# Decoder layer: two self-attention operations given to GpSimd, and the score shift in two steps

### What does this kernel compute?

```python
def _layernorm(x, axis=-1, eps=1e-05):
    m = jnp.mean(x, axis=axis, keepdims=True)
    v = jnp.var(x, axis=axis, keepdims=True)
    return (x - m) / jnp.sqrt(v + eps)
...
    def _L0_attn_ref(h, w_qc, w_qup, w_k, w_v, g_qnorm, g_knorm, w_gate, b_gate, sink_logit, w_out_group, w_out):
...
        q = (h @ w_qc @ w_qup).reshape(b, t, H, D).transpose(0, 2, 1, 3)
        q = _rmsnorm(_apply_partial_rope(q, cos, sin), g_qnorm)
        k = _rmsnorm(_apply_partial_rope(h @ w_k, cos, sin), g_knorm)
        v = h @ w_v
...
        scores_full = jnp.einsum('bhqd,bkd->bhqk', q, k) * scale
        ps = jax.nn.softmax(jnp.where(tok_sel, scores_full, NEG), -1)
        sel_out = jnp.einsum('bhqk,bkd->bhqd', ps, v)
...
        pw = jax.nn.softmax(jnp.concatenate([jnp.where(sw[None, None], scores_full, NEG), sink], -1), -1)
        sw_out = jnp.einsum('bhqk,bkd->bhqd', pw[..., :t], v)
...
        mixed = g[..., 0:1] * comp_out + g[..., 1:2] * sel_out + g[..., 2:3] * sw_out
...
    x = x + _L0_attn_ref(_layernorm(x, axis=-1), ...)
    x = x + _L0_xattn_ref(_layernorm(x, axis=-1), ctx_1024, ...)
    x = x + _L0_ffn_ref(_layernorm(x, axis=-1), ...)
```

### What does the change do?

- The normalised input of batch b+2 (`a_hn`) is made by GpSimd, right after it has made the reciprocal deviation, and no longer by DVE at step 3. Batches 0 and 1 keep DVE.
- The low part of the keys (`a_KS`) is made by GpSimd for all batches, with a semaphore of its own that PE's key transposes wait for.
- In `dve_shift` the clamped maxima are no longer stored in float32: the clamp writes the float16 high part directly, and one operation clamps (from above only) and subtracts the high part. That is one dependent DVE operation fewer in each of the two shifts of a batch.
- An unused semaphore is dropped.

```diff
--- before.py
+++ after.py
@@ -1197,7 +1197,6 @@
         self.pcs = sb("a_pcs", [P, 2, 2 * H, NB], F32)
         self.pcT = sb("a_pcT", [2 * H * NB, P], F32)
         self.mneg = sb("a_mneg", [P, 2, 4, 2, 2], F32)
-        self.mcl = sb("a_mcl", [P, 2, 4, 2, 2], F32)
         self.mst_all = sb("a_mst", [P, 2, P], F16)
         self.mst = self.mst_all[:, :, 0:4 * H].rearrange("p s (h w a) -> p s h w a", w=2, a=2)
         self.mT = sb("a_mT", [P, 2, k.S], F16)
@@ -1232,6 +1231,7 @@
         self.rope_ready = S("rope_ready", 1)
         self.qn_ready = S("qn_ready", 1)
         self.QShi_ready = S("QShi_ready", 2)
+        self.KSlo_ready = S("KSlo_ready", 1)
         self.QSlo_ready = S("QSlo_ready", 2)
         self.cgT_ps = S("cgT_ps", 1)
         self.CT_ready = S("CT_ready", 1)
@@ -1280,7 +1280,7 @@
         self.kc_step = S("kc_steps", 3)
         self.cg_step = S("cg_steps", 3)
         self.gate_step = S("gate_steps", 8)
-        self.shift_step = S("shift_steps", 3)
+        self.shift_step = S("shift_steps", 2)
         self.tail_step = S("tail_steps", 7)
         self.O, self.LB = k.ps[:, 4, :], k.ps[:, 5, :]
         self.X, self.Y = k.ps[:, 6, :], k.ps[:, 7, :]
@@ -1327,10 +1327,7 @@
                 .then_inc(self.ve_ready.sem, 1)
         if what == "hn":
             dve.wait_ge(self.rstd_ready.sem, self.rstd_ready.value(n, 1))
-            for s in range(2):
-                last = dve.tensor_scalar(self.hn[:, s, :], tile(s), self.mv[:, s, 0:1],
-                                         self.rstd[:, s:s + 1], ALU.subtract, ALU.mult)
-            last.then_inc(self.hn_ready.sem, 1)
+            self.normalise(dve, n)
         if what == "hTlo":
             dve.wait_ge(self.hThi_ready.sem, self.hThi_ready.value(n, 1))
             dve.tensor_tensor(self.hTlo[:, :], self.X[:, 0:k.S], self.hThi[:, :], ALU.subtract)\
@@ -1373,9 +1370,6 @@
         if what == "QSlo":
             for s in range(2):
                 dve.wait_ge(self.QShi_ready.sem, self.QShi_ready.value(n, s + 1))
-                if s == 1:
-                    dve.tensor_tensor(self.KS[:, :, 2:4, :], bc(self.qn[:, :, H, :], 2, 2), self.KS[:, :, 0:2, :],
-                                      ALU.subtract)
                 dve.tensor_tensor(self.QS[:, s, :, 1, :], self.qn[:, s, 0:H, :], self.QS[:, s, :, 0, :],
                                   ALU.subtract).then_inc(self.QSlo_ready.sem, 1)
         if what == "kc":
@@ -1472,6 +1466,7 @@
                 last.then_inc(self.Q_ps.sem, 1)
         if what == "KT":
             pe.wait_ge(self.Q_ready[0].sem, self.Q_ready[0].value(n, 1))
+            pe.wait_ge(self.KSlo_ready.sem, self.KSlo_ready.value(n, 1))
             for s in range(2):
                 for a in range(2):
                     last = pe.transpose(self.X.bitcast(F16)[:, a * k.S + s * P:a * k.S + (s + 1) * P],
@@ -1575,6 +1570,16 @@
         pool.tensor_tensor(self.rstd[:, :], self.ve[:, :], self.k.minus_half[:, 0:2], ALU.pow)\
             .then_inc(self.rstd_ready.sem, 1)
 
+    def normalise(self, eng, n):
+        for s in range(2):
+            last = eng.tensor_scalar(self.hn[:, s, :], self.k.x_all[:, self.k.tile0 + n * 2 + s, :], self.mv[:, s, 0:1],
+                                     self.rstd[:, s:s + 1], ALU.subtract, ALU.mult)
+        last.then_inc(self.hn_ready.sem, 1)
+
+    def pool_normalise(self, pool, n):
+        pool.wait_ge(self.rstd_ready.sem, self.rstd_ready.value(n, 1))
+        self.normalise(pool, n)
+
     def pool_rope(self, pool, n):
 
         k, H = self.k, self.H
@@ -1590,6 +1595,12 @@
         pool.wait_ge(ready.sem, ready.value(n, 1))
         half = self.k.minus_half[:, 0:2 * (heads.stop - heads.start)].rearrange("p (s h) -> p s h", s=2)
         pool.tensor_tensor(self.rq[:, :, heads], self.ms[:, :, heads], half, ALU.pow).then_inc(self.rq_ready.sem, 1)
+
+    def pool_keys_low(self, pool, n):
+
+        pool.wait_ge(self.QShi_ready.sem, self.QShi_ready.value(n, 2))
+        pool.tensor_tensor(self.KS[:, :, 2:4, :], bc(self.qn[:, :, self.H, :], 2, 2), self.KS[:, :, 0:2, :],
+                           ALU.subtract).then_inc(self.KSlo_ready.sem, 1)
 
     def pool_query_norms(self, pool, n):
         self.pool_norms(pool, n, self.msq_ready, slice(0, self.H))
@@ -1633,10 +1644,9 @@
         dve.wait_ge(self.max_done.sem, self.max_done.value(b, 2 * u + 2))
         st, hs = self.shift_steps, slice(4 * u, 4 * u + 4)
         st.start(b * 2 + u)
-        st.done(dve.tensor_scalar(self.mcl[:, u], self.mneg[:, u], CLAMP, -CLAMP, ALU.min, ALU.max))
         m = lambda a: self.mst[:, :, hs, :, a].rearrange("p s h w -> p h w s")
-        st.done(dve.tensor_copy(m(0), self.mcl[:, u]))
-        st.done(dve.tensor_tensor(m(1), self.mcl[:, u], m(0), ALU.subtract))
+        st.done(dve.tensor_scalar(m(0), self.mneg[:, u], CLAMP, -CLAMP, ALU.min, ALU.max))
+        st.done(dve.scalar_tensor_tensor(m(1), self.mneg[:, u], CLAMP, m(0), ALU.min, ALU.subtract))
         parts = lambda a: self.mst[:, :, hs, :, a].rearrange("p s h w -> p w s h")
         dve.tensor_tensor(self.nm[:, par, 0:2, :, hs], parts(0), parts(1), ALU.add).then_inc(self.m_ready.sem, 1)
 
@@ -1981,8 +1991,6 @@
                 if h == 1:
                     self.dve_tail(dve, b, 1 - par, 2)
                 if h == 3:
-                    if ahead:
-                        self.dve_early(dve, st, b + 2, "hn")
                     self.dve_tail(dve, b, 1 - par, 3)
                     if more:
                         self.dve_front(dve, None, b + 1, 1 - par, "kc")
@@ -2058,6 +2066,7 @@
         self.pool_rope(pool, 0)
         self.pool_query_norms(pool, 0)
         self.pool_key_norms(pool, 0)
+        self.pool_keys_low(pool, 0)
         self.k.self_pool_windows(pool)
         self.k.self_pool_select(pool)
         pool.memset(self.OT[:, :, :, :], 0.0)
@@ -2067,8 +2076,12 @@
         self.pool_query_norms(pool, 1)
         self.pool_key_norms(pool, 1)
         pool.wait_ge(self.k.cleared, 2)
-        for b in range(0, self.k.B - 2):
+        for b in range(0, self.k.B - 1):
+            self.pool_keys_low(pool, b + 1)
+            if b + 2 == self.k.B:
+                break
             self.pool_rstd(pool, b + 2)
+            self.pool_normalise(pool, b + 2)
             self.pool_rope(pool, b + 2)
             self.pool_query_norms(pool, b + 2)
             self.pool_key_norms(pool, b + 2)
@@ -2345,7 +2358,6 @@
         self.x_weights_loaded = sem("x_weights_loaded")
         self.ctx_loaded = sem("ctx_loaded")
         self.x_split = sem("x_split")
-        self.x_used = sem("x_phase_done")
         self.router = Router(self)
         self.cross = Cross(self)
```

### What did one profiled run look like?

How to read it: one execution, slowest core, us unless ns; L and a number is a source line. 1 busy time by engine, 2 the same in 40 slices (tenths; PEclk the granted TensorE clock), 3 DMA queues, 4 the chain that set the end, 5 groups by cost and what they waited for, 6 DMA issues and landing times.

```text
span 1215.9 us, 33747 instructions
## 1 busy us (share of the span) xinstructions
PE 1013.7 (83%) x13530; PEld 745.8 (61%) x13530; DVE 832.4 (68%) x2786; ACT 578.8 (48%) x1301; POOL 372.1 (31%) x486
## 2 busy tenths in 40 slices
PE   2589999999999999975888887888888896399991
PEld 1367777777777777653555565555555553299991
DVE  5589999999999999752566676666667652244444
ACT  1255555555555555422466565554556551165550
POOL 6422222222222222003002424342424314355552
PEclk8599999999999999985899898888889875599996
DMA  4000000000000009991000000000000000122226
GB/s 123 1 2 11 2 11 2 11 2 11 2 11 2 11 2 233 208 199 27 2 2 2 19 2 19 1 20 2 19 2 19 15 6 19 44 75 74 80 62 207
DMA packets 61240, 47.46 MB, mean 39 GB/s; under 512 B 6317, under 2 KB 55376, under 8 KB 60576
## 3 DMA queue, kind: packets, MB, share of 16 engines
q1 hardware_dynamic: 56496, 36.71, 13.7%
q0 software_dynamic: 4592, 8.60, 2.1%
HBM read 17.57 MB, written 28.64 MB: 38 GB/s over the span
## 4 chain that ended last, share of the span: by engine, by line
DVE 46%; PE 38%; issue 5%; ACT 5%; POOL 2%; SPq 2%; DMA 1%; POOLq 0%; DVEq 0%; ACTq 0%
PE ps L378 6%; PE ps L754 5%; DVE x_mneg L765 4%; PE ps L837 4%; DVE a_mneg L1625 3%; PE ps L666 3%; DVE a_mixm L1751 3%; PE ps L804 3%; DVE a_mneg L1628 2%; PE ps L748 2%; DVE x_mneg L764 2%; ACT x_E L826 2%; DVE a_mixm L1754 2%; PE ps L366 1%; PE ps L367 1%
## 5 line engine op out<-in xcount | busy, mean ns | idle before, releaser
L826 ACT ACTIVATE x_E<-ps 128x512 f32<-128x512 f32 x256 | 153.9, 615 | 67.2 <-PE ps L804 67.0
L754 PE MATMUL ps<-x_QM,x_KT 32*128 32x256 f16 (+2 forms) x768 | 107.6, 250 | 26.7 <-DVE x_mneg L765 13.0
L764 DVE TENSOR_REDUCE x_mneg<-ps 128x2 f32<-128x384 f32 x128 | 71.2, 557 | 77.2 <-PE ps L748 76.0
L1105 POOL TENSOR_TENSOR x_rstd<-x_ve,minus_half 128x2 f32<-128x2 f32 x16 | 11.5, 718 | 313.9 <-DVE x_ve L622 313.9
L1585 POOL TENSOR_TENSOR a_rope<-a_qraw,rope_sb 128x144 f32<-128x144 f32 x32 | 16.0, 500 | 294.9 <-ACT a_sq L1541 294.9
L1678 ACT ACTIVATE a_E<-ps 128x512 f32<-128x512 f32 x128 | 77.9, 609 | 57.7 <-PE ps L1670 57.7
L765 DVE TENSOR_REDUCE x_mneg<-ps 128x2 f32<-128x640 f32 x128 | 104.2, 814 | 0.0
L478 POOL DMA_INDIRECT expert_rows<-f_ost,f_idu x78 | 76.7, 983 | 65.3 <-DVE f_ost L447 52.2
L754 PEld LDWEIGHTS ps<-x_QM,x_KT 32*128 32x128 f16 x768 | 55.1, 96 | 65.1 <-issue 26.2
L1708 ACT COPY a_OT<-ps 128x448 f32<-128x448 f32 x65 | 34.6, 532 | 122.2 <-PE ps L1689 122.2
L837 PE MATMUL ps<-x_E,x_V 128*10 128x256 f32 (+2 forms) x1560 | 79.4, 343 | 0.8 <-ACT x_E L826 0.8
(11 more groups left out here) (361 smaller groups left out, 2803.9 us busy)
## 6 DMA issues: line engine op xcount, KB each, us to landing
sorted_rows<-pad_row SPq DMA_DIRECT2D x8, 2080.0 KB, 27.6
f_xs<-sorted_rows SPq DMA_DIRECT2D x39, 130.0 KB, 2.2
f_y<-expert_rows SPq DMA_DIRECT2D x4, 1024.0 KB, 8.3
ffn_raw<-in_L_ffn_W_dram SPq DMA_DIRECT2D x8, 256.0 KB, 2.6
out_dram<-f_y SPq DMA_DIRECT2D x8, 256.0 KB, 5.4
expert_rows<-f_ost,f_idu POOLq DMA_INDIRECT x78
sorted_rows<-r_rows,r_posu POOLq DMA_INDIRECT x64, 2.3
ctx_all<-in_ctx_dram SPq DMA_DIRECT2D x1, 512.0 KB, 6.9
```

The source lines that it names most:

```text
L754: pe.matmul(out, weights, moving, start=start, stop=False, skip_group_check=True)
L764: dve.tensor_reduce(m[:, :, 0], S[:, :, 0:192], AX.X, ALU.max, negate=True)
L826: act.activation(self.E32[:, u % 2, h % 4, :], self.t_bank(h), ACT.Exp).then_inc(self.exp_done.sem, 1)
```

### How long did it take before?

| | us |
|---|---|
| median of 3 runs | 1210.14 |
| lowest, highest | 1209.86, 1213.92 |
| profiled execution, its own time | 1217.64 |
| span of that execution's profile | 1215.9 |
| PE busy in the span | 1013.7 (83%) |
| DVE busy | 832.4 (68%) |
| ACT busy | 578.8 (48%) |
| POOL busy | 372.1 (31%) |

### What happened to the run time?

The kernel now needs 0.58% less time.

| | before | after |
|---|---|---|
| median of 19 runs, us | 1212.97 | 1205.80 |
| lowest, highest, us | 1207.24, 1218.39 | 1203.30, 1209.69 |
| profiled execution, us | 1217.64 | 1208.78 |

The ratio after/before is 0.9942, with a 95% interval from 0.9927 to 0.9957: the kernel became faster by 0.58%, about 7 us. The time lies just inside the upper edge of the range that was given (1206 us). The 7.2 us are about 0.6 of the 12 us that the forecast's sum came to, and a little under half of the 15 us between 1212.97 us and the 1198 us forecast.

What follows compares the result with a forecast made beforehand. In self-attention PE and DVE are nearly full, with the chain of waits over DVE and the gain capped by PE's idle time. About 0.9 us a batch over some 15 batches, 13 us, less 1 us: 1198 us, between 1191 and 1206.

Steps and rivals of the forecast that it cites:

- the forecast's sum: Whole kernel: about 0.9 us a batch over some 15 batches, 13 us, less about 1 us for the start.
- the 0.9 us of the forecast: Self-attention batch: 0.34 us (keys) and 0.42 us (clamps) in full, plus a quarter of the normalisation's 0.51 us.
- the 1.27 us that left VectorE (DVE): Each self-attention batch: normalisation 0.51 us, keys' low part 0.34 us and two clamps 0.42 us leave DVE.
- DVE carries the chain before: Self-attention: the chain of waits runs almost wholly over DVE, through all three operations that the change touches.
- PE has little left to give: Self-attention: PE is busy 57.36 of 60 us and can give back only its idle time, 1.32 us a batch.
- Wrong step 1: Both shifts of a batch: one clamp less in each, about 0.21 us each, 0.42 us counted in full.
- these waits: PE in each batch: waits for the maxima, 0.46 us, and the shift, 0.72 us, shortened by keys and clamps.
- Wrong step 2: Self-attention batch: the keys' low part leaves DVE and its 0.34 us a batch is gained in full.
- such hold-ups as the way to a slower kernel: DVE beside GpSimd: 1.09 us twice a batch, 2.18 against 0.9 us gained, about 1229 us; chance of slower 0.04.
- Wrong step 3: Mixing products: normalisation's 0.51 us lets them start earlier, but most turns into DVE's waiting; a quarter counted.
- TensorE's idle time of the whole batch, 1.32 us: Self-attention: 60 - 57.36 us of PE idle in two batches, 1.32 us a batch, is all PE can give back.
- The start: Kernel's start: GpSimd waits for batch 0's keys before making the masks; about 1 us lost.

### Why was the prediction half wrong?

**The main cause of the outcome.** The change shortens a self-attention batch by 0.37 us, not by the 0.9 us of the forecast, because 0.9 us of the 1.27 us that left VectorE (DVE) bought nothing. The two clamps and the normalisation, 0.93 us of DVE's work, could shorten only one stretch of the batch, from TensorE's first spread products to the copy of the next shift, and there TensorE's own work let 13.58 us fall only to 13.25 us. The keys' low part, 0.34 us, lay in another stretch, and 0.25 us of it came back as a stall of DVE behind GpSimd. The shift in two steps, put alone into the kernel before, gives 0.285 us a batch; adding the keys' low part on GpSimd gives 0.08 us more; adding the normalisation on GpSimd gives 0.00. Thirteen batches lasted 388.73 us before and 383.71 after. That the kernel's 1205.80 us still fell inside the forecast's range, by 0.2 us, is owed to the width of the range and not to its terms.

**Right: the way it went, and the limit behind it.** The forecast argued that DVE carries the chain before, and that PE has little left to give. The chain's share of DVE fell from 46% to 33% of the span and PE's rose from 38% to 51%.

**Wrong step 1: the two clamps, counted "in full", because they "shorten just these waits" of TensorE for the maxima and the shift.** The two clamps were sized at 0.42 us a batch and brought 0.285 with nothing else changed. The second half's clamp did take 0.21 us off DVE (0.92 to 0.71 us from the maxima to the end of the shift), but the time from there to PE's next products grew by the same (0.38 to 0.59 us). From the half's first maxima to those products it is 4.67 to 4.69 us in all eight kernels measured, whatever DVE does in it: PE's scores and values and three ScalarE copies (`a_OT`, `a_KT`, `a_cT`) take that long. TensorE's wait for the shift, 0.72 us, is mostly time in which it would have waited anyway, for the last of those copies: with the clamps alone that wait fell to 0.52 us (6.2 us in 12 batches), and a new one of 0.25 us (3.0 in 12) for `a_cT` stood behind it. What the clamp gave was a head start for DVE into the next stretch: TensorE's later spread products, which wait for DVE, came 1.84 us after its first ones instead of 2.05. At the end of that stretch lies the first half's clamp, and the two together found 0.33 us to gain and not 0.42. The idle time before one instruction was read as time that could be gained; it can only be gained down to the next releaser behind it. It was also read from one batch: the wait of 0.46 us for the maxima is 0.12 us in every second batch, and a wait of 0.20 us for DVE's mixing operation was not counted.

**Wrong step 2: the keys' low part, counted with 0.34 us.** Its price on DVE was right: with the operation left out from batch 2 on, or run on GpSimd at a moment when DVE reads PSUM, the stretch is 0.33 to 0.34 us shorter than with it on DVE. But in the change it runs on GpSimd while DVE makes the second split of the queries. In every second batch GpSimd comes first, DVE's split takes 1.18 us instead of 0.68, and DVE loses 0.49 us from the copy of the first shift to the maxima (11.67 against 11.18 us). 0.33 less half of 0.49 leaves 0.08 us a batch. The forecast named such hold-ups as the way to a slower kernel, from a 1.27 us operation at the start, and put them at two a batch or at none; it was one of 0.49 us in every second batch, and its sum had no term for it. The Trainium skill has the rule for this, in "SBUF — State Buffer", section "Who interferes with whom": a DVE instruction with two SBUF inputs contends with a GpSimd instruction that reads SBUF, and the order of issue decides who is blocked. By that rule both operations qualify (each subtracts one SBUF tensor from another), and the trace agrees: 1.78 us for two splits where GpSimd's began first, 1.18 us for GpSimd's 0.67 us operation where DVE's did.

**Wrong step 3, a small one: a quarter of the normalisation's 0.51 us.** It was worth 0.00 us on top of the clamps: with it put back on DVE two batches took 59.05 us against 59.04. The stretch in which it lay had 13.58 - 13.25 = 0.33 us to give before TensorE, which in its larger part runs almost without a pause, sets its length, and the two clamps use that up. Without the clamps, moving the normalisation and the keys gave 0.15 us there. The forecast took TensorE's idle time of the whole batch, 1.32 us, as the cap, where for this operation only the 0.33 us of that stretch were to be had.

**The start.** 1 us was taken off for it. The first batch's end came 1.12 us later in the profile after (95.03 against 93.91 us). But in the eight profiled executions it lies between 93.7 and 95.9 us, and the latest is a kernel in which GpSimd doesn't wait for the keys. The granted clock of TensorE differs there too: from 70 to 75 us it is 0.70 in the profile after, a mean of its full level of 2.4 GHz and its lower one of 1.2 GHz, when the engine had been busy for 2.57 of the 5 us ahead; in the profile before it is 1.00 there, but 0.76 from 60 to 65 us. So the trace doesn't show that the mask work's delay cost anything. The hold-ups of DVE that went with it only moved, from the keys' block means (1.27 and 1.85 us, normally 0.17) to the compressed scores (1.18 and 1.98 us, normally 0.18).

**What stays open.** The batches explain 5.0 us of the 7.2 us between the medians; the interval of the ratio allows 5.2 to 8.9 us. In the profiles self-attention, whose last batches run on to about 550 us and not to the 490 us named at the start, ends 3.9 us earlier (546.7 against 550.6 us) and the span is 8.9 us shorter. The other 5.0 us of the profiles lie in cross-attention and the experts, whose instructions are the same. That part lasted between 655.4 and 665.3 us in the eight profiled executions, and the one of before is the longest, so one profile of each kernel can't tell an effect of the change from that spread; no run isolated it. In the other direction, the change with the normalisation back on DVE has batches as short as the full change's, but a ratio to the kernel before of 0.9994 (0.9972 to 1.0017) over its ten runs; why is not known. And no run took a single clamp, so how the 0.285 us divide between the two is open.

### What carries over to other kernels?

Before an operation is moved off a busy engine, cut the loop at the points where the engines wait for each other, and ask of each stretch how much shorter the second longest path through it is. What is removed beyond that is lost there; at best the engine enters the next stretch with a head start, and that stretch has its own limit. The idle time summed over the whole loop is not this limit: it was 1.32 us a batch here, and the stretch that three of the four removed operations could shorten had 0.33 us to give. An operation given to GpSimd wants a place where it doesn't stand beside a DVE operation with two inputs in SBUF, for instance where DVE reads PSUM. One more wait on GpSimd, which put its keys' operation behind DVE's splits with no work removed, made two batches 0.46 us shorter here (59.04 to 58.58 us).

### What did the runs show of the hardware?

- Of a GpSimd and a DVE operation that both subtract one SBUF tensor from another, the one that starts second is held up: GpSimd's goes from 0.67 to 1.18 us, or DVE's from 0.68 to 1.18 us. Beside a DVE reduction from PSUM the same GpSimd operation took 0.67 us in all 14 batches.
- The hold-up at the start ends with GpSimd's instruction. Before, one small DVE operation ended at 36.67 + 1.27 = 37.94 us and another at 38.17 + 1.86 = 40.03 us, while GpSimd's two operations on the selection table ran from 35.91 to 37.91 us and from 37.98 to 40.00 us. After, the two held-up operations ended at 42.66 and 44.88 us, and GpSimd's pair at 40.62 + 4.22 = 44.84 us.
- The float32 normalisation of two 128x128 tiles takes 0.59 us on DVE (0.34 us for one) and 1.58 us on GpSimd (0.80 us for one) in the timelines.
